# An eight-sequence adaLN block: the first phase in another order, with four sequences convolved by accumulating matmuls

**Profile.** One profiled execution on the slowest core, in us unless ns is written; L12 is line 12 of the kernel. 1 busy time (PEld: TensorE's weight loads), 2 busy tenths in 40 slices (PEclk: granted clock), 3 DMA queues, 4 the chain that ended last, 5 costly groups with the idle time before them and its releaser, 6 DMA issues.

```text
span 350.3 us, 2606 instructions
## 1 busy us (share of the span) xinstructions
PE 270.4 (77%) x584; PEld 109.1 (31%) x584; DVE 263.2 (75%) x352; ACT 218.5 (62%) x349; POOL 228.1 (65%) x118
## 2 busy tenths in 40 slices
PE   3298484400579997998899699979969995999995
PEld 3143230000114332442344244324413441443441
DVE  2867256999998997799989989978996999722000
ACT  1125878657367857877786687678675667435442
POOL 1411150599999989959997997999699867500100
PEclk9999986555569998999999999989996999899999
DMA  7950850674453316350752453153415000000000
GB/s 208 338 229 4 275 204 2 242 245 159 140 181 115 130 60 213 120 177 13 229 188 89 123 211 126 57 213 128 171 37 174 2 0 30 1 0 0 30 2 30
DMA packets 16048, 42.87 MB, mean 122 GB/s; under 512 B 1632, under 2 KB 6112, under 8 KB 15904
## 3 DMA queue, kind: packets, MB, share of 16 engines
q1 hardware_dynamic: 15744, 42.28, 35.6%
q10 hardware_dynamic: 288, 0.42, 0.4%
HBM read 40.34 MB, written 2.36 MB: 122 GB/s over the span
## 4 chain that ended last, share of the span: by engine, by line
PE 58%; ACT 17%; DVE 14%; issue 7%; POOL 2%; DMA 1%; ACTq 0%; DVEq 0%; POOLq 0%
PE bank L364 22%; PE bank L373 19%; DVE s_ring L745 4%; PE bank L349 3%; PE bank L328 3%; ACT bank L495 2%; POOL s_acc L866 2%; ACT g_ring L557 2%; ACT h L549 2%; PE bank L336 2%; PE bank L332 2%; DVE bu_ring L732 2%; ACT net_sb L564 2%; DVE x_norm L782 1%; DVE dt_ring L705 1%
## 5 line engine op out<-in xcount | busy, mean ns | idle before, releaser
L745 DVE TENSOR_TENSOR_SCAN s_ring<-bank,bu_ring 128x512 f32<-128x512 f32 x128 | 152.3, 1214 | 18.1 <-ACT bank L495 17.6
L866 POOL TENSOR_TENSOR s_acc<-s_acc,s_ring 128x1024 f32<-128x1024 f32 x47 | 110.6, 2353 | 18.4 <-DVE s_ring L745 16.9
L557 ACT ACTIVATE g_ring<-bank,cols_sb 128x512 f32<-128x512 f32 x96 | 66.1, 688 | 65.7 <-PE bank L364 65.6
L364 PE MATMUL bank<-h,w_sb 128*128 128x512 f32 x192 | 102.7, 626 | 0.0
L373 PE MATMUL bank<-g_ring,w_sb 128*128 128x512 f32 x192 | 99.4, 602 | 0.0
L495 ACT ACTIVATE bank<-dt_ring,a_neg 128x512 f32<-128x512 f32 x128 | 87.5, 689 | 14.2 <-DVE s_ring L745 13.8
L846 POOL TENSOR_TENSOR bu_ring<-b_rep,u_two 128x1024 f32<-128x1024 f32 x24 | 56.6, 2362 | 0.1
L364 PEld LDWEIGHTS bank<-h,w_sb 128*128 128x128 f32 x192 | 38.2, 199 | 49.2 <-issue 47.7
L373 PEld LDWEIGHTS bank<-g_ring,w_sb 128*128 128x128 f32 x192 | 36.1, 193 | 51.6 <-issue 41.8
L732 DVE TENSOR_TENSOR bu_ring<-b_rep,bank 128x1024 f32<-128x1024 f32 x40 | 48.0, 1200 | 0.0
L866 POOL TENSOR_TENSOR s_acc<-s_ring 128x1024 f32<-128x1024 f32 x8 | 18.9, 2359 | 15.8 <-DVE s_ring L745 15.8
(11 more groups left out here) (97 smaller groups left out, 258.3 us busy)
## 6 DMA issues: line engine op xcount, KB each, us to landing
b_rep<-b_dram SPq DMA_DIRECT2D x64, 512.0 KB, 4.5
x_res<-in_xT SPq DMA_DIRECT2D x1, 2048.0 KB, 11.7
outT<-out_sb SPq DMA_DIRECT2D x8, 256.0 KB, 2.1
s_ring<-in_x SPq DMA_DIRECT2D x3, 512.0 KB, 8.7
w_sb<-in_w SPq DMA_DIRECT2D x2, 768.0 KB, 7.4
s_ring<-in_x SPq DMA_DIRECT2D x2, 256.0 KB, 3.8
wmod_sb<-in_wmod ACTq DMA_DIRECT2D x1, 384.0 KB, 4.2
b_dram<-b_sb SPq DMA_DIRECT2D x8, 32.0 KB, 4.1
```

The lines of the kernel that those rows point to most:

```text
L364: nc.tensor.matmul(hidden_bank(n), w1_sb[:, e, m * 128:(m + 1) * 128], h2[:, e], start=True, stop=True).then_inc(hid_mm, 1)
L557: nc.scalar.activation(g_ring[:, n % G_RING], hidden_bank(n), ACT.Relu, bias=col("b1", t)).then_inc(hid_done, 1)
L745: nc.vector.tensor_tensor_scan(s_ring[:, group % S_RING, n % PAIR], bank[:, q % A_RING, :], bu_ring[:, group % BU_RING, n % PAIR], 0.0, AL ...
L866: nc.gpsimd.tensor_tensor(s_acc[:], first, s_ring[:, (GROUPS * i + g) % S_RING], ALU.add).then_inc(added, 1)
```

**Timings so far.**

| | before |
|---|---|
| device time, median of 3 (lowest to highest) | 350.44 us (350.18 to 351.03) |
| the profiled execution: its time, its span | 352.17 us, 350.3 us |
| TensorE matmul busy | 270.4 us (77%) |
| VectorE busy | 263.2 us (75%) |
| ScalarE busy | 218.5 us (62%) |
| GpSimd busy | 228.1 us (65%) |
| first matmul, first convolving matmul | at 5.42, at 18.43 us |
| first decay of the scan | at 57.25 us |

**Reference program.**

```python
x = L0_attn_x                                   # (8, 512, 128), fp32
mod = (silu(c) @ wmod).reshape(8, 6, 1, -1)     # sa, ca, ga, sb, cb, gb
h = layernorm(x) * (1 + ca) + sa
# first half, for each of the 8 sequences
xc, z = split(h @ W_in.T)                                 # 128 + 128
xconv = xc[t-1]*conv_w[:,0] + xc[t]*conv_w[:,1] + xc[t+1]*conv_w[:,2]
xs = silu(xconv)
dt_param, Bp, Cp = split(xs @ W_x.T, (64, 16, 16))
dt = softplus(dt_param @ W_dt.T + b_dt) + 1e-5
A = exp(-exp(A_log) * dt);  Bx = Bp * dt * xs             # 16 states
s_t = A_t * s_{t-1} + Bx_t;  ssum = s.sum(-1)             # scan over 512 steps
x = x + ga * ((Cp @ W_C.T * ssum + D_param * xs) @ W_out.T * silu(z))
# second half: layernorm and modulation again, a shared net (128-512-128, relu)
# and one of two expert nets for each token, by the larger gate score
x = x + gb * ffn(layernorm(x) * (1 + cb) + sb)
```

**Change tried.**

`PE_TAPS` goes from 2 to 4: sequences 2 and 3 are convolved by matmuls as well. The loads are issued in another order (`wlow` earlier, `wsq` behind the third load of x). The loops over sequences of the first phase are replaced, on TensorE, ScalarE, VectorE and GpSimd, by a written list of operations in another order; the x and the z projection are separate operations in it, as are statistics and moments. VectorE normalises the first sequence before the modulation's small operations and makes `cen` later; the dt sum stands ahead of all convolutions. ScalarE issues middle taps ahead of the SiLU of earlier sequences, and `silu_z` waits for the x projection as well. Nothing behind the first phase is edited.

```diff
@@ -39,12 +39,11 @@
 N_COLS = _at
 
 CHUNKS = T // 128
-AHEAD = 2
 
 X_LOADS = [(0, 1), (1, 2), (2, 4), (4, 6), (6, 8)]
 XN_BANKS = 3
 
-PE_TAPS = 2
+PE_TAPS = 4
 TAPS = 3
 DT_RING = 2
 
@@ -214,18 +213,21 @@
                 sp.wait_ge(out_done, f + 1)
                 sp.dma_start(outT[:, f * T:(f + 1) * T], out_sb[:]).then_inc(stored, 16)
 
+            def load(tile, src, done):
+                sp.dma_start(tile, src).then_inc(done, 16)
+
             load_x(0)
-            sp.dma_start(ident_sb[:], ident).then_inc(ld_ident, 16)
             load_x(1)
-            sp.dma_start(wsq_sb[:], wsq).then_inc(ld_wsq, 16)
-            sp.dma_start(conv_rep[:], conv_rows.partition_broadcast(128)).then_inc(ld_conv, 16)
+            load(wlow_sb[:], wlow, ld_wlow)
+            load(ident_sb[:], ident, ld_ident)
+            load(conv_rep[:], conv_rows.partition_broadcast(128), ld_conv)
             load_x(2)
-            sp.dma_start(wlow_sb[:], wlow).then_inc(ld_wlow, 16)
+            load(wsq_sb[:], wsq, ld_wsq)
             load_x(3)
             load_x(4)
-            sp.dma_start(w1_sb[:], w1).then_inc(ld_w1, 16)
-            sp.dma_start(w2_sb[:], w2).then_inc(ld_w2, 16)
-            sp.dma_start(x_res[:], xT).then_inc(ld_xT, 16)
+            load(w2_sb[:], w2, ld_w2)
+            load(w1_sb[:], w1, ld_w1)
+            load(x_res[:], xT, ld_xT)
             store_b(0)
             for g in range(GROUPS):
                 spread_b(0, g)
@@ -250,52 +252,86 @@
                     last = nc.tensor.transpose(bank[:, b % XN_BANKS, c * 128:(c + 1) * 128], x_tok[:, b, c], ident_sb[:])
                 last.then_inc(xnt_mm, 1)
 
-            def project(b):
+            def project_x(b):
                 pe.wait_ge(h1_done, b + 1)
                 out = bank[:, 4 + b % 2, :]
                 if b - 2 >= PE_TAPS:
                     pe.wait_ge(conv_done, 2 * (b - 1 - PE_TAPS))
                 elif b >= 2:
                     pe.wait_ge(xs_done, b - 1)
+                if b == 0:
+                    pe.wait_ge(ld_wsq, 16)
+                    pe.wait_ge(taps_set, 1)
                 if b >= PE_TAPS:
                     nc.tensor.matmul(out, w_xc, seq(h1_all, b), start=True, stop=True).then_inc(xc_mm, 1)
                 else:
-                    if b == 0:
-                        pe.wait_ge(taps_set, 1)
                     h1 = seq(h1_all, b)
                     nc.tensor.matmul(out, w_taps[:, 1], h1, start=True, stop=False)
                     nc.tensor.matmul(out[:, 1:T], w_taps[:, 0], h1[:, 0:T - 1], start=False, stop=False)
                     nc.tensor.matmul(out[:, 0:T - 1], w_taps[:, 2], h1[:, 1:T], start=False, stop=True).then_inc(xc_mm, 1)
+
+            def project_z(b):
+                pe.wait_ge(h1_done, b + 1)
+                if b == 0:
+                    pe.wait_ge(ld_wsq, 16)
                 if b >= 2:
                     pe.wait_ge(zs_done, b - 1)
                 nc.tensor.matmul(bank[:, 6 + b % 2, :], w_z, seq(h1_all, b), start=True, stop=True).then_inc(z_mm, 1)
 
-            pe.wait_ge(ld_wmod, 16)
-            pe.wait_ge(cond_done, 1)
-            for m in range(6):
-                last = nc.tensor.matmul(prep[:, m * BATCH:(m + 1) * BATCH], wmod_sb[:, m * D:(m + 1) * D], c_silu[:],
-                                        start=True, stop=True)
-            last.then_inc(mod_mm, 1)
+            def modulation_products():
+                pe.wait_ge(ld_wmod, 16)
+                pe.wait_ge(cond_done, 1)
+                for m in range(6):
+                    last = nc.tensor.matmul(prep[:, m * BATCH:(m + 1) * BATCH], wmod_sb[:, m * D:(m + 1) * D], c_silu[:],
+                                            start=True, stop=True)
+                last.then_inc(mod_mm, 1)
+
+            def low_rank():
+                pe.wait_ge(ld_wlow, 16)
+                pe.wait_ge(mod_step, 1)
+                nc.tensor.matmul(prep[:, D:2 * D], wlow_sb[:, 0:D], wlow_sb[:, D:2 * D], start=True, stop=True)
+                nc.tensor.matmul(prep[:, 2 * D:3 * D], wlow_sb[:, 2 * D:3 * D], wlow_sb[:, 3 * D:4 * D],
+                                 start=True, stop=True).then_inc(low_mm, 1)
+
+            def first_b():
+                pe.wait_ge(mod_step, 1)
+                pe.wait_ge(low_done, 2)
+                pe.wait_ge(xs_done, 1)
+                nc.tensor.matmul(prep[0:STATES], w_b, seq(xs_all, 0), start=True, stop=True).then_inc(b_mm, 1)
+
+            def first_dt():
+                pe.wait_ge(b_copied, 1)
+                nc.tensor.matmul(prep, m_dt[:], seq(xs_all, 0), start=True, stop=True).then_inc(dt_mm, 1)
+
+            modulation_products()
             pe.wait_ge(ld_ident, 16)
-            for b in range(AHEAD):
-                transposes(b)
-            pe.wait_ge(ld_wlow, 16)
-            nc.tensor.matmul(prep[:, D:2 * D], wlow_sb[:, 0:D], wlow_sb[:, D:2 * D], start=True, stop=True)
-            nc.tensor.matmul(prep[:, 2 * D:3 * D], wlow_sb[:, 2 * D:3 * D], wlow_sb[:, 3 * D:4 * D],
-                             start=True, stop=True).then_inc(low_mm, 1)
-            pe.wait_ge(ld_wsq, 16)
-            for b in range(BATCH):
-                project(b)
-                if b + AHEAD < BATCH:
-                    transposes(b + AHEAD)
-                if b == 1:
-                    pe.wait_ge(mod_step, 1)
-                    pe.wait_ge(low_done, 2)
-                    pe.wait_ge(xs_done, 1)
-                    nc.tensor.matmul(prep[0:STATES], w_b, seq(xs_all, 0), start=True, stop=True).then_inc(b_mm, 1)
-                if b == 2:
-                    pe.wait_ge(b_copied, 1)
-                    nc.tensor.matmul(prep, m_dt[:], seq(xs_all, 0), start=True, stop=True).then_inc(dt_mm, 1)
+            transposes(0)
+            low_rank()
+            project_x(0)
+            transposes(1)
+            project_z(0)
+            project_x(1)
+            transposes(2)
+            project_z(1)
+            transposes(3)
+            first_b()
+            project_x(2)
+            project_z(2)
+            first_dt()
+            project_z(3)
+            transposes(4)
+            project_x(3)
+            transposes(5)
+            project_x(4)
+            transposes(6)
+            project_z(4)
+            transposes(7)
+            project_x(5)
+            project_z(5)
+            project_x(6)
+            project_x(7)
+            project_z(6)
+            project_z(7)
             pe.wait_ge(ld_w1, 16)
             pe.wait_ge(ld_w2, 16)
             pe.wait_ge(gate_set, 1)
@@ -444,6 +480,8 @@
                                      scale=col("conv", 1)).then_inc(conv_mid, 1)
 
             def silu_z(b):
+
+                act.wait_ge(xc_mm, b + 1)
                 act.wait_ge(z_mm, b + 1)
                 nc.scalar.activation(seq(zs_all, b), bank[:, 6 + b % 2, :], ACT.Silu).then_inc(zs_done, 1)
 
@@ -495,34 +533,55 @@
                 nc.scalar.activation(bank[:, q % A_RING, :], dt_ring[:, i % DT_RING], ACT.Exp,
                                      scale=a_neg[:, n:n + 1]).then_inc(decay_done, 1)
 
-            act.wait_ge(mod_done, 1)
-            for b in range(AHEAD):
-                modulate(b)
-            for b in range(BATCH):
-                if b > PE_TAPS:
-                    silu_conv(b - 1)
+            def silu_x(b):
                 if b < PE_TAPS:
                     silu_xc(b)
                 else:
-                    middle_tap(b)
-                silu_z(b)
-                if b + AHEAD < BATCH:
-                    modulate(b + AHEAD)
-                if b == 2:
-                    copy_b(0, prep[0:STATES])
-                if b == 3:
-                    dt_absolute(0, prep)
-                    dt_positive(0, prep)
-                    act.wait_ge(consts_set, 3)
-                    nc.scalar.preload_act_table_set("natural_log_exp_and_others")
-                    dt_exponential(0)
-                    nc.scalar.activation(a_pos[:], col("a_log", 0, STATES), ACT.Exp).then_inc(a_exp_done, 1)
-                    dt_logarithm(0)
-                    act.wait_ge(a_exp_done, 1)
-                    nc.scalar.activation(a_neg[:], a_pos[:], ACT.Copy, scale=-1.0).then_inc(a_ready, 1)
-                if b == 6:
-                    copy_u(0)
-            silu_conv(BATCH - 1)
+                    silu_conv(b)
+
+            def first_step_size():
+                dt_absolute(0, prep)
+                dt_positive(0, prep)
+                act.wait_ge(consts_set, 3)
+                nc.scalar.preload_act_table_set("natural_log_exp_and_others")
+                dt_exponential(0)
+                nc.scalar.activation(a_pos[:], col("a_log", 0, STATES), ACT.Exp).then_inc(a_exp_done, 1)
+                dt_logarithm(0)
+                act.wait_ge(a_exp_done, 1)
+                nc.scalar.activation(a_neg[:], a_pos[:], ACT.Copy, scale=-1.0).then_inc(a_ready, 1)
+
+            act.wait_ge(mod_done, 1)
+            modulate(0)
+            silu_x(0)
+            modulate(1)
```

(91 more changed lines are left out.)

**Estimate beforehand.** The first phase, up to the first decay at 57.25 us, was taken to bound: 4 us at the head, nothing to minus 1 in the middle, 3 in the tail, about 6 us earlier, giving 344.5 us, range 340.5 to 348.5.

**Outcome.** Faster: a run takes 3.1% less time than it did.

| | before | after |
|---|---|---|
| device time, median (lowest to highest) | 350.74 us (350.18 to 351.73, 4 runs) | 340.2 us (338.39 to 342.79, 4 runs) |
| ratio of the times, 95% interval | | 0.9694 (0.9658 to 0.9731) |
| the profiled execution: its time, its span | 352.17, 350.3 us | 342.79, 341.0 us |
| first convolving matmul | 18.43 | 12.22 |
| sum of the first step size: begin | 41.90 | 33.21 |

The medians lie 10.5 us apart and the first decays of the two traces as well; the two traced executions lie only 9.4 us apart, since the stretch behind the first decay took 1.2 us longer in the one after.

A forecast was written before the change was run, and what follows sets the result against it.

The forecast's parts named there:

- The phase passes through to the end: Up to the first decay at 57.25 us: what the first phase saves reaches the end almost whole; 293 us remain behind.
- The head: First phase up to the first convolving matmul: it starts near 14.5 us instead of 18.43, a gain of 4 us.
- The middle: TensorE and ScalarE, 18.4 to 41.9 us: 3.4 us of added matmuls, about as much idle time filled; nothing to minus 1.
- The tail: From 42.59 us to the first decay, middle taps issued ahead: 10 us instead of 13.3, a gain of 3.
- The added matmuls: TensorE, first phase: four more in each of two sequences, 3.4 us; four sequences instead of six take the tail's taps.
- The way to the other side: First phase: TensorE pauses during the first step size, its clock falls to half, phase ends no sooner; 352 us, slower 0.05.

The follow-up runs named there:

- the new head alone: Kernel before with new load order, VectorE normalising sequence 0 first, TensorE projecting it before transposing sequence 1; ratio 0.9874 (two of four runs), median 350.47 us.

**Why the prediction was right in direction and too small.**

**The main cause.** The kernel became 10.5 us faster, 350.74 to 340.2 us, because the first phase's operations stand in another order, and not because more of the convolution is on TensorE (`PE_TAPS` 4 instead of 2). With the new order and two sequences convolved by matmuls instead of four the kernel took 342.77 us, ratio 0.9718 (0.9649 to 0.9787), beside 341.02 us, ratio 0.9699 (0.9626 to 0.9772), for the whole change on the same chip. With four sequences convolved by matmuls in the old order it took 355.35 us, ratio 1.0077, slower than before.

**The phase passes through to the end: right.** The prediction said that what the first phase saves reaches the end, with 293 us behind the first decay. The first decay moved from 57.25 to 46.74, by 10.5 us, as much as the medians. Behind it lie 293.1 us of the span before and 294.3 after, so that of the two traced executions one is 9.4 us shorter; the 1.2 us go with the granted clock, as the last section shows. From the first decay to the first product of sequence 0's second layer norm on VectorE all eight traces have the same 45.2 us, whatever the first phase did.

**The sum.** The prediction added 4 us at the head, 3 us in the tail and in the middle between nothing and a loss of 1 us. That makes 6 to 7 us, and the forecast took the low end. Measured from the first convolving matmul, from the end of the step size's sum and from the first decay, the parts are 6.2 us at the head, 2.5 in the middle and 1.8 in the tail, 10.5 in all.

**The head: right mechanism, its size off, 6.2 us instead of 4.** The prediction started the first convolving matmul near 14.5, since the square weights are now issued behind the third load of x; it began at 12.22 (before: 18.43). The mis-sized term is the landing of those weights: GpSimd could begin the taps at 11.08, where a start near 14.5 supposes about 13.4. GpSimd's scales for the first normalising were ready at 6.77 too, not at the 8.61 of before, because VectorE's first statistics no longer stand behind a wait for the identity. And not all of the head's saving passes through, as the prediction took for granted. The kernel before with the new head alone had its first convolving matmul at 12.29, but its first decay at 53.62, 3.6 us earlier than before, because ScalarE then waited 3.23 us for VectorE's outer taps of sequence 2.

**The middle: this step failed.** From the first convolving matmul to the end of the step size's sum the prediction expected no gain or up to 1 us of loss, counting 3.4 us of further matmuls in two sequences against about as much filled idle time. The stretch became 2.5 us shorter, 24.2 to 21.7 us. Up to TensorE's product for the step size the count was about right: 15.3 us before, 15.8 after. What it had left out is how long that product then lies ready. ScalarE took it up 4.0 us after it began before, and 1.1 us after it began in the changed kernel; from there to the end of the sum both take 4.8 us. These are the rows of before:

```profile
33.74 1.12 PE L298 MATMUL bank<-xs_all,m_dt 128*128 128x512 f32 x2 [1.38 <-ACT b_sb L462]
...
37.78 0.69 ACT L468 ACTIVATE dt_log<-bank,cols_sb 128x512 f32<-128x512 f32 x1
...
41.90 0.69 DVE L705 SCALAR_TENSOR_TENSOR dt_ring<-dt_log,bank 128x512 f32<-128x512 f32 x1 [6.47 <-ACT dt_log L481]
...
44.18 2.02 PE L261 MATMUL bank<-zs_all,wsq_sb 128*128 128x512 f32 x2 [5.00 <-DVE xs_all L669]
```

So what failed is that the prediction gave no price to the place of the step size in ScalarE's list. Before, the product lay ready from about 34.9 us, but ScalarE came to it at 37.78, behind a middle tap, a z SiLU and a modulation of later sequences. Then ScalarE gave it and the table loads 5.5 us without a break, VectorE stood waiting for the logarithm with the outer taps of sequence 3 behind the sum, and TensorE stood waiting 5.0 us for the PSUM bank that those taps read. After, the product begins at 28.03 and ScalarE takes it at 29.09, just when it would wait for the convolving matmuls of sequence 3. With that one block moved back behind the z SiLU of sequence 3, the changed kernel took 345.61 us, ratio 0.983 (0.9781 to 0.988), and its first decay came at 50.92 instead of 46.74: at the first decay this place alone is worth 4.2 us, and ScalarE waited about 4 us more for TensorE in that kernel (6.0 us in all against 2.0).

**The tail: right mechanism, 1.8 us instead of 3.** From the end of the sum to the first decay it took 14.7 us before and 12.8 after. The round trip ScalarE, VectorE, ScalarE of 2.81 us for each sequence is gone, as said; with middle taps put back behind the SiLU of the sequence before, the changed kernel took 347.62 us, ratio 0.9874 (0.9814 to 0.9933), and its first decay came 2.9 us later, with 1.27 us of VectorE's waiting in each of the two rounds read. The gain is smaller than forecast because more of ScalarE's work stands behind the earlier sum: from 34 to 44 us it is busy 9.86 of 10 us, and so it bounds the tail itself.

**The added matmuls: counted as part of the benefit, in the traces a small cost.** The prediction let two sequences fewer shorten the tail. In the new order the kernel with four matmul sequences has its first decay at 46.74 and 46.49 in two traces, and with two at 45.74, 0.8 to 1.0 us earlier, in one trace. In the old order four cost 2.0 us (59.23 against 57.25). They save ScalarE two middle taps of 0.7 us and VectorE four outer taps, but put 3.4 us of matmuls ahead of SiLUs that ScalarE waits for: 1.5 us at sequence 2 in the changed kernel, and 2.9 and 3.8 us at sequences 2 and 3 in the old order. Between the medians of the new order, 342.77 us with two and 341.02 us with four, no such cost can be told.

**The way to the other side** was that TensorE pauses during the step size, falls to the lower clock, and the phase gains nothing. The clock did not fall: it is 1.00 from 34 to 44 us after, where it was 0.57 on average from 44 to 48 before. The kernel with the step size late shows that the danger was real: TensorE waited 4.3 us for VectorE's taps there, and its granted clock was 0.66 on average from 44 to 50 us. It was the early step size that removed the pause. That the clock stayed up is not what made the phase shorter, though: before, all of ScalarE's waits from the end of the second table load to the first decay are for VectorE's taps (3.4 us in five waits), none for TensorE.

**What remains of the size.** The parts are not independent. The head alone gives 3.6 us at the first decay; undoing the step size's place costs 4.2 and undoing the middle taps ahead costs 2.9. Together that is 10.7 beside 10.5 measured, but two of the three are measured by taking away and one by adding, each in one trace, so the closeness proves no sum.

**What to carry to other kernels.**

Where several engines work through fixed lists, the place of a block in the list of a busy engine can be worth as much as its length, as the 4.2 us here: a block that others wait for (here the step size, 4.2 us with its table load) belongs where that engine would wait anyway. In a chain that goes from engine to engine and back, issue the first step of the next items ahead of the last step of this one. Count what an added matmul delays before counting what it takes off the other engines.

**What the runs showed of the hardware that was not expected.**

The moment at which TensorE's granted clock comes back behind the first phase moves the time by up to 2.8 us, and it differs between executions of one kernel. All eight traces reach the first product of the second layer norm, VectorE's, 45.2 us behind the first decay, most of the way with the granted clock at 0.5. The stretch from there to the same place of the next sequence is 31.18 us in the kernel before and 34.02 in the changed one. The windows view of before, from that place on:

```profile
102.44:109.94 7.50, 6.02 (x14) 2.64 (x15) 6.75 (x7) 5.93 (x11) 7.36 (x4) 1.00 0.45 147
109.94:133.62 23.68, 21.87 (x50) 8.42 (x48) 21.98 (x23) 17.32 (x30) 21.27 (x12) 1.00 0.27 92
```

And of the changed kernel:

```profile
91.92:99.42 7.50, 6.02 (x7) 2.47 (x8) 5.44 (x6) 3.68 (x7) 7.36 (x4) 0.50 0.45 166
99.42:125.94 26.52, 24.72 (x56) 9.72 (x54) 23.39 (x23) 19.70 (x34) 21.32 (x12) 1.00 0.24 82
```

In the same 7.5 us TensorE did 14 recorded matmuls at 1.00 (2.4 GHz) and 7 at 0.50 (1.2 GHz). The same changed kernel in its other trace did 11 at a mean of 0.71, and the stretch took 32.6 us. The changed kernel with two matmul sequences had a clock of 0.96 in those 7.5 us and again 31.18 us. These 2.8 us and the 1.0 us of its earlier first decay make 3.8 of the 4.1 us by which its profiled run was shorter than the changed kernel's (338.69 against 342.79).

The later sequences show the same dependence. The second such stretch took 32.80 us at a mean granted clock of 0.95 before, and 31.35 us at 1.00 after, so that 1.4 of the 2.8 us came back there; this is why only 1.2 us of the 10.5 were lost between the two traces behind the first decay. Over all eight traces the way from sequence 0's product to sequence 7's took 214.4 to 220.5 us of the same work.

The four runs of the changed kernel are in the order of their mean granted clocks: 338.39 us at 0.924, 339.42 at 0.919, 340.98 at 0.914 and 342.79 at 0.910. So the wider spread of the new kernel's times (before has 350.18 to 351.73) goes with the clock; where the untraced runs lost it is not shown, and the mean alone does not always tell: with the step size late the shortest run, 344.68 us, has 0.900 and the three of about 345.6 us have 0.906. The Trainium skill, TensorE: Matmul & The Clock Gate, in the section What's actually happening, says that activity releases the lower rate and that the same kernel can run a different number of matmuls before the release from run to run. The two traces of the changed kernel agree, with 7 and 11 matmuls in the same 7.5 us; over all eight the rise comes anywhere from just before that place of the work to about 7.5 us behind it.

A change of ScalarE's table takes 1.32 us from the end of one activation to the start of the next (30.47 to 31.79). The Trainium skill, ScalarE: Activation LUTs, in the section on what a table load costs, gives about 1.28 us for the load and another 1.38 us for a drain, 2.66 us in all for every switch. The load agrees; the drain does not show in this trace, and the measurement decides.
